# Sorting 65 instead of 60 edge groups ahead of the last convolution of a graph network

### Which function is being tuned?

```python
def _sage_conv(x, src, dst, W_l, b_l, W_r):          # layers 1 and 2
    agg = segment_sum(x[src], dst, num_segments=6250)
    agg = agg / max(cnt, 1)[:, None]
    return agg @ W_l + b_l + x @ W_r
h = relu(_sage_conv(x, ...)); h = relu(_sage_conv(h, ...))
x = layernorm(x + h @ W_out + b_out)

# the edge convolution
out = concat([x[row], edge_attr], axis=1)            # 206250 x 128
out = selu(out @ W1a + b1a) @ W1b + b1b
mean = segment_sum(out, col) / max(counts, 1)[:, None]
h = concat([x, mean, u[batch]], axis=1)
x = layernorm(x + selu(h @ W2a + b2a) @ W2b + b2b)
```

### What was edited?

Thirteen ranges of five groups are sorted instead of twelve, so 65 groups, and 137 instead of 142 are gathered. The five more are sorted in stage 1, where blocks 4, 8, 11, 12 and 13 now sort two groups each, the second placed by TensorE at count group 36 and slotted by VectorE at 44. With 65 groups there are 169 units instead of 156. In layer 2 ScalarE issues the load of a group one group earlier in the blocks that follow one with three groups. The counts of the last two blocks are not stored, since layer 2 takes them from SBUF. One sum of the final check is put in another PSUM bank.

```diff
@@ -69,7 +69,7 @@
 DEEP = 6
 
 RG = 5
-NR = 12
+NR = 13
 PG = RG * NR
 NEGC = NEG - PG
 CELL = 2 * P
@@ -79,18 +79,20 @@
 PRING = 5
 UNIT_RING = 3
 FIRST_SORT = 3
-IN_STAGE1 = NSB - FIRST_SORT
+TWO_IN = (4, 8, 11, 12, 13)
+STAGE1 = [0 if s < FIRST_SORT else 2 if s in TWO_IN else 1 for s in range(NSB)]
+SORTED_IN = [list(range(sum(STAGE1[:s]), sum(STAGE1[:s + 1]))) for s in range(NSB + 1)]
+IN_STAGE1 = sum(STAGE1)
 SOONER = IN_STAGE1 + 5
 FOUR_IN = (2, 5, 8, 11)
 LAYER2 = [4 if s in FOUR_IN else 3 for s in range(NSB)]
 FIRST = [PG - sum(LAYER2[s:]) for s in range(NSB + 1)]
 PLACES = {3: (1, 3, 6), 4: (0, 1, 3, 6)}
-FROM_SP = IN_STAGE1 + 4
-PLACE_AT = 16
-SLOT_AT = 32
+FROM_SP = IN_STAGE1 + 3
+PLACE_AT = (16, 36)
+SLOT_AT = (32, 44)
 END_PARTS = NSB - 3
 ENDS_IN = 16 * 2 * (END_PARTS + 2)
-TOTALS = 4 * -(-NEG // 4)
 
 
 def cell_tiles(r):
@@ -187,7 +189,7 @@
     wide_table = dram("overlapping_rows", [TROWS, WROWS * 2 * ROW], F32)
 
     firsts_d = dram("first_dst", [P, RPP], I16)
-    A_d = dram("counts_matrix", [NSB, P, SRC_BLOCKS * SBN], FP16)
+    A_d = dram("counts_matrix", [NSB - 2, P, SRC_BLOCKS * SBN], FP16)
     hp_d = dram("h1_parts", [3, NPAD, H], BF16)
     h1_d = dram("h1_rows", [NPAD, H], F32)
     p_d = dram("source_terms", [NPAD, F], F32)
@@ -541,7 +543,7 @@
             return cnt_ps[q % 2][:, 0:NCELL] if IN_STAGE1 <= q < SOONER else t_ps[:, SBN:SBN + NCELL]
 
         def sorted_in(s):
-            return [s - FIRST_SORT] if FIRST_SORT <= s < FIRST_SORT + IN_STAGE1 else []
+            return SORTED_IN[s]
 
         def fin_stage(h, stage):
             n = h - FIN_SLOT - stage
@@ -605,14 +607,14 @@
                     sp.dma_start(xm[:, 1 - half, :, :], by_node(x, s - 1)).then_inc(xm_in[1 - half], 16)
                 if s >= 2:
                     store_h(s - 2, half)
-                    load_group(s - 2)
+                    for q in sorted_in(s + 1) if s < NSB - 1 else range(IN_STAGE1, FROM_SP):
+                        load_group(q)
                     if s == FIRST_SORT + 1:
                         sp.wait_ge(pm_gone[0], 16 * EJ)
-                    if s - 2 < NR:
-                        blank(s - 2)
-                if s == NSB - 1:
-                    for q in range(s - 1, FROM_SP):
-                        load_group(q)
+                    for r in range(s - 2, s - 1 if s < NSB - 1 else NR):
+                        blank(r)
+                if s >= NSB - 2:
+                    return
                 sp.wait_ge(counts_moved, (s + 1) * SB_GROUPS + 2)
                 sp.dma_start(A_d[bass.ds(s, 1), :, :].rearrange("a p n -> (a p) n"), A_sb[:, half, :]).then_inc(A_stored[half], 16)
 
@@ -660,8 +662,8 @@
 
             sp.wait_ge(xT_ready, NSB - 1)
             load_hx(0, 0)
-            sp.wait_ge(A_stored[0], 16 * PAIRS)
-            sp.wait_ge(A_stored[1], 16 * PAIRS)
+            sp.wait_ge(A_stored[0], 16 * (PAIRS - 1))
+            sp.wait_ge(A_stored[1], 16 * (PAIRS - 1))
 
             def superblock2(s, half, at_before=None):
                 sp.wait_ge(agg2_ready, s)
@@ -1156,7 +1158,7 @@
                 if not isinstance(m, int) or m < NSB - 1:
                     act.wait_ge(hT_turned, m + 1)
                     act.activation(hTs[:, :], t_ps[:, 0:SBN], ACT.Copy).then_inc(hT_moved, 1)
-                if s is not None:
+                if s is not None and (s == 1 or LAYER2[s - 1] == 4):
                     load_group(FIRST[s] + 2)
                 act.wait_ge(h2_turned, m + 1)
                 act.activation(h2T, t2_ps[:, 0:SBN], ACT.Copy).then_inc(h2_moved, 1)
@@ -1173,8 +1175,7 @@
                 if s is not None:
                     load_group(FIRST[s] + 4)
                     move_agg2(s)
-                    if LAYER2[s] == 4:
-                        load_group(FIRST[s] + 5)
+                    load_group(FIRST[s] + 5)
 
             def move_agg2(s):
                 act.wait_ge(agg2_ready, s + 1)
@@ -1431,8 +1432,8 @@
                         turn_first(1)
                     if k == (LATE_TURN if known and s == 0 else 3 * BG) - 1 and (not known or s < NSB - 1):
                         turn_windows(s + 1)
-                    if k == PLACE_AT:
-                        for q in sorted_in(s):
+                    for q, at in zip(sorted_in(s), PLACE_AT):
+                        if k == at:
                             place_group(q)
                     if known and s == 0:
                         continue
@@ -1616,7 +1617,7 @@
             pe.wait_ge(base_made, 1)
             pe.matmul(t2_ps[:, 0:NEG], ones_r, base_f, start=True, stop=True).then_inc(bases_ready, 1)
 
-            pe.matmul(t2_ps[:, TOTALS:TOTALS + NR * NCELL], ones16[:, :], pm_total[:, :, :], start=True, stop=True, skip_group_check=True).then_inc(bases_ready, 1)
+            pe.matmul(v_ps[:, 0:NR * NCELL], ones16[:, :], pm_total[:, :, :], start=True, stop=True, skip_group_check=True).then_inc(bases_ready, 1)
             pe.wait_ge(chkB_made, 3)
             pe.matmul(t2_ps[0:1, 0:1], chk[:, 7:8], ones_c[:, :], start=True, stop=True).then_inc(chkB_sum, 1)
 
@@ -1893,15 +1894,16 @@
                 if not known or s < NSB - 2:
                     dve.wait_ge(fine_in, 16 * SETS * (s + 3))
                     find_windows(s + 2)
-                for q in sorted_in(s):
+                for i, (q, at) in enumerate(zip(sorted_in(s), SLOT_AT)):
                     sort_group(q)
-                    make_hot(s, half, begun, SLOT_AT)
-                    begun = SLOT_AT
-                    own_terms(s - 2)
+                    make_hot(s, half, begun, at)
+                    begun = at
+                    if i == 0:
+                        own_terms(s - 2)
                     slot_group(q)
                 if s >= 2 and not sorted_in(s):
-                    make_hot(s, half, begun, SLOT_AT)
-                    begun = SLOT_AT
+                    make_hot(s, half, begun, SLOT_AT[0])
+                    begun = SLOT_AT[0]
                     own_terms(s - 2)
                 make_hot(s, half, begun, SB_GROUPS)
 
@@ -2160,7 +2162,7 @@
             step(dve.tensor_reduce(chk_p[0:1, 0:1], base_off.rearrange("a r i -> a (r i)"), AX_X, ALU.add))
             full_flat = aggS[:, 0, 0:NR * NCELL]
             full_cells = full_flat.rearrange("p (r b) -> p r b", b=NCELL)
-            step(dve.scalar_tensor_tensor(full_cells, t2_ps[:, TOTALS:TOTALS + NR * NCELL].rearrange("p (r b) -> p r b", b=NCELL), 1.0 / P,
+            step(dve.scalar_tensor_tensor(full_cells, v_ps[:, 0:NR * NCELL].rearrange("p (r b) -> p r b", b=NCELL), 1.0 / P,
                                           pm_first[:, :, 1:NCELL + 1], ALU.mult, ALU.is_le))
             step(dve.tensor_reduce(chk_p[:, 1:2], full_flat, AX_X, ALU.add))
             step(dve.tensor_tensor(chk_p[0:1, 2:3], chk_p[0:1, 0:1], chk_p[0:1, 1:2], ALU.add))
```

### What does the profiler show before the change?

One profiled execution on the slowest core, in us unless ns is written; L12 is line 12 of the kernel. 1 busy time (PEld: TensorE's weight loads), 2 busy tenths in 40 slices (PEclk: granted clock), 3 DMA queues, 4 the chain that ended last, 5 costly groups with the idle time before them and its releaser, 6 DMA issues. The chain is left out here.

```text
span 2587.8 us, 53172 instructions
## 1 busy us (share of the span) xinstructions
PE 2099.7 (81%) x18808; PEld 1547.7 (60%) x18808; DVE 1593.5 (62%) x3209; ACT 1000.1 (39%) x2287; POOL 1827.1 (71%) x1859
## 2 busy tenths in 40 slices
PE   1899999999999999955887788887788788766753
PEld 1555555555555555535766676676676666656653
DVE  6889999994545555454655656565566555543433
ACT  3777787772000000023433334333333333332322
POOL 5535767646777777767777777777777777777775
PEclk9999999998999999966989998889899989986665
DMA  8368778769767878724333333333333333332212
GB/s 295 107 227 247 211 234 259 197 226 251 237 183 222 244 236 243 172 75 118 79 67 77 76 72 69 77 74 74 68 77 69 72 75 76 70 64 55 51 40 45
DMA packets 501618, 350.13 MB, mean 135 GB/s; under 512 B 378596, under 2 KB 452767, under 8 KB 497693
## 3 DMA queue, kind: packets, MB, share of 16 engines
q1 hardware_dynamic: 385571, 274.97, 37.6%
q0 software_dynamic: 54240, 57.27, 10.3%
q10 hardware_dynamic: 61562, 14.60, 3.1%
HBM read 201.07 MB, written 145.49 MB: 134 GB/s over the span
## 5 line engine op out<-in xcount | busy, mean ns | idle before, releaser
L985 POOL DMA_INDIRECT A_sb<-source_terms,src_cur x1132 | 1082.5, 956 | 345.2 <-issue 340.6
L936 POOL DMA_INDIRECT sorted_edges<-pm_row,pm_to x480 | 523.0, 1090 | 178.8 <-issue 137.6
L1870 DVE TENSOR_TENSOR arena<-iota_code,arena 128x2048 f16<-128x2048 f16 (+1 forms) x392 | 438.4, 1186 | 27.5 <-PE cnt_ps L1415 25.4
L1080 ACT ACTIVATE A_sb<-cnt_ps 128x392 f32 (+1 forms) x784 | 383.8, 498 | 125.1 <-PE cnt_ps L1415 84.4
L1544 PE MATMUL agg_ps<-A_sb,arena 128*128 128x448 f16 x1911 | 382.3, 358 | 0.0
L1415 PEld LDWEIGHTS cnt_ps<-arena 128*128 128x128 f16 x3136 | 190.5, 101 | 214.9 <-issue 167.9
L1415 PE MATMUL cnt_ps<-arena 128*128 128x98 f16 x3136 | 281.4, 214 | 31.8 <-ACT A_sb L1080 26.6
L1646 PE MATMUL agg_ps<-A_sb 128*65 128x48 f32 x2264 | 188.6, 245 | 140.9 <-DVE A_sb L2206 140.9
L2193 DVE TENSOR_TENSOR cnt_ps<-cnt_ps,A_sb 128x512 f32<-128x512 f32 (+1 forms) x142 | 98.2, 692 | 315.1 <-DMA A_sb<-source_terms,src_cur 305.5
L1544 PEld LDWEIGHTS agg_ps<-A_sb,arena 128*128 128x128 bf16 x1911 | 187.2, 99 | 167.7 <-issue 9.9
L1228 ACT ACTIVATE A_sb<-cnt_ps 128x512 f32<-128x512 f32 (+1 forms) x142 | 84.3, 594 | 490.4 <-DVE cnt_ps L2193 477.6
(11 more groups left out here) (308 smaller groups left out, 3425.5 us busy)
## 6 DMA issues: line engine op xcount, KB each, us to landing
counts_matrix<-A_sb SPq DMA_DIRECT2D x14, 5488.0 KB, 17.0
A_sb<-counts_matrix SPq DMA_DIRECT2D x12, 5488.0 KB, 18.9
arena<-in_edge_attr_dram SPq DMA_DIRECT2D x93, 256.0 KB
sorted_edges<-zrow SPq DMA_DIRECT2D x12, 1716.0 KB, 12.0
arena<-sorted_edges SPq DMA_DIRECT2D x156, 128.0 KB
A_sb<-source_terms,src_cur POOLq DMA_INDIRECT x1132
overlapping_rows<-A_sb SPq DMA_DIRECT2D x1, 13056.0 KB, 39.4
A_sb<-in_edge_attr_dram SPq DMA_DIRECT2D x48, 256.0 KB
```

What stands on the lines that cost most here:

```text
L936: pool.indirect_dma_start(out=sorted_d, out_offset=bass.IndirectOffsetOnAxis(ap=pm_to[:, k, j:j + 1], axis=0), in_=pm_row[:, k, j, :], in_ ...
L985: pool.indirect_dma_start(out=gath[k][:, j * F:(j + 1) * F], out_offset=None, in_=p_d, in_offset=bass.IndirectOffsetOnAxis(ap=src_cur[k][: ...
L1080: act.activation(Asb(half)[:, :, bass.ds((b * BG + k) * GROUP, GROUP)].rearrange("p b (w j) -> p b w j", j=PAIR), cnt_ps[k % 2][:, 0:SUB * ...
L1870: ins = dve.tensor_tensor(hot_rows[:, slots], iota_code[:, 0:n, :].unsqueeze(1).to_broadcast([P, AT_ONCE * SUB // 2, n, 2]), turned[:, bas ...
```

### How fast was the old version?

| | |
|---|---|
| profiled execution, time and span | 2589.51 us, 2587.8 us |
| TensorE (PE) busy | 2099.7 us, 81% |
| VectorE (DVE) busy | 1593.5 us, 62% |
| ScalarE (ACT) busy | 1000.1 us, 39% |
| GpSimd (POOL) busy | 1827.1 us, 71% |
| DMA | 350.13 MB, mean 135 GB/s |
| 750 to 1160 us (layer 2): PE idle until DVE's pm_scan (line 1981) | 14.7 us, 6 times |
| first and last scatter (line 936) | 209.4 and 1138.3 us |

### Did it help?

Faster: a run takes 1.8% less time than it did.

The changed kernel takes 2547.86 us (median of 4 runs, 2542.29 to 2550.35) against 2593.22 us before: ratio 0.9816, 95% interval 0.9802 to 0.9829, or 45 us less.

What follows compares the result with a forecast made beforehand. GpSimd's gathers were taken to bound the last convolution, from about 1150 us. The terms summed as 2593.5 - 50 + 5 + 15 - 4 - 1 = 2558 us; the stated prediction was 2559 us, range 2544 to 2579 us.

Steps and rivals of the forecast that it cites:

- 40 gathers fewer on GpSimd: Last convolution: five more sorted groups take 40 gathers of 1.26 us each off the bounding GpSimd queue, -50 us.
- The 13 more units: Last convolution: 13 more sorted units load TensorE, which has 18% to spare, and sometimes make gathers wait, +5 us.
- The feared rival: Last convolution: 1.6 units overrun 10.1 us, each of 107 slots about 0.7 us longer, 2638 us; slower: chance 0.03.
- Stage 1, put at +15 us: Stage 1: five sorts with slots cost VectorE 19.5 us, of which its slack hides perhaps 4, +15 us.
- The stores, put at -1 us: Two stores left out remove DMA traffic that no engine waits for, -1 us.
- Layer 2, put at -4 us: Layer 2: loads one group ahead may remove some of TensorE's few waits for the sort, -4 us; 44 groups stay.
- The backlog of GpSimd: Stage 1: 40 more scatters, 1.09 us each and their issue, fit GpSimd's waits at the price of a small backlog.

### Why was the prediction right, and which of its terms were not?

**The main cause: 40 gathers fewer on GpSimd, which sets the length of the edge convolution.** The forecast was that 40 gathers of 1.26 us each, -50 us, leave a queue that runs without rest, and that 5 us of it are lost again. The gathers took 1426.2 us from first to last before and 1380.5 us after. In all three kernels with 142 gathered groups it was 1426.2 to 1427.1 us, in all five with 137 groups 1376.9 to 1382.0 us, whatever else was changed. GpSimd's timeline of the kernel before at that place:

```profile
1702.80 0.94 POOL L985 DMA_INDIRECT A_sb<-source_terms,src_cur  x1 [0.30 <-issue]
1704.04 0.94 POOL L985 DMA_INDIRECT A_sb<-source_terms,src_cur  x1 [0.30 <-issue]
1705.29 0.94 POOL L985 DMA_INDIRECT A_sb<-source_terms,src_cur  x1 [0.30 <-issue]
```

One starts every 1.25 us, with nothing between them but the issue. The Trainium skill ("Perfetto Trace Analysis", section "GPSIMD Engine Instruction") advises to time GpSimd's instructions by the spacing of their starts and not by their reported duration. The trace agrees: 40 times the spacing of 1.25 us is 50 us, 40 times the duration of 0.94 us is 38, and the gathers' stretch became 45.7 us shorter.

**The 13 more units, put at +5 us: the mechanism was wrong.** The forecast let the 13 units of sorted tiles, which replace the gathered ones, load TensorE until it sometimes makes the gathers wait. The saving was indeed about 4 us short of 50, but with the 13 units left out of the changed kernel the gathers still took 1381.2 us against 1380.5 and the kernel 2548.6 us against 2547.9. That -50 and +5 add up to the measured -45.7 is luck. The shortfall is not the units'; a gather's median was 953 ns after against 947 before, and 947 again in the kernel with late loads (1376.9 us), which has all 169 units. What moves it by these 4 us stays open. The feared rival, a TensorE too slow for 1.6 units in the time of eight gathers, did not happen: between 1500 and 1700 us it was busy 165.0 of 200 us after, 164.9 before.

**Stage 1, put at +15 us: the price was right, the balance +9.** The forecast took 3.9 us of VectorE for each of five second groups, less a little slack. Measured from one of TensorE's transposes of x's rows to the next, one set to a block, blocks 4, 8, 11, 12 and 13 grew by 3.9, 5.4, 3.1, 2.4 and -0.1 us, together 14.7, but stage 1 ended only 9.1 us later. With the VectorE operations of the second groups alone added to the kernel before, it took 2610.3 us against 2595.5, 15 us more. Most of the difference between +15 and +9 is TensorE's granted clock, which was low elsewhere in the kernel before: 0.96 in block 2 (40.0 us, and 38.8 at 1.00 after) and 0.89 in the last 32 us of the stage, whose sums took 2.6 us less at 1.00 after. Block 13 of the kernel before, and the two-group blocks 12 and 13 after:

```profile
550.00:591.00 41.00, 39.59 (x362) 24.38 (x360) 35.54 (x48) 29.91 (x65) 19.54 (x14) 0.92 0.72 216
```

```profile
520.52:561.65 41.13, 36.97 (x370) 22.92 (x368) 40.19 (x61) 30.75 (x68) 31.18 (x24) 1.00 0.73 218
561.65:602.66 41.01, 36.80 (x366) 22.33 (x364) 39.83 (x60) 30.06 (x65) 31.20 (x22) 1.00 0.46 88
```

Before, that block had one group and a granted clock of 0.92 and was already 41 us long. After, it has two groups, a full clock, and is as long. In the kernel without extra sorts the same block, at a full clock and without its store, took 38.2 us. The clock also went the other way: block 8 after, at 0.92, took 44.2 us. So the 9 us are the price of VectorE less what the clock happened to give; no run here set the clock.

**The stores, put at -1 us because no engine waits for them: this step failed.** With the two stores put back into the changed kernel it took 2557.2 us, 9 us more, and the time from the last sums of layer 1 to the first of layer 2 went from 6.9 to 20.1 us. TensorE waited 9.9 us for the last block's x rows, which stood behind a store of 5488 KB in SyncE's queue, and then worked for 9.8 us at a granted clock of 0.50 where the changed kernel took 6.4 at 0.95. Of these 13.2 us layer 2's blocks gave 11.3 back. In the kernel before, the trace showed only 1.7 us of that wait, and with VectorE's work alone added to that kernel, stores and all, the gap was 6.6 us. So the stores alone do not make the long gap; it appeared in the two kernels that had them together with the extra groups, whose loads, scatters and last zero fill crowd that moment. Which of these it takes, no run shows.

**Layer 2, put at -4 us: the step was half right.** The forecast was that loads issued one group earlier take away some of TensorE's waits for the sort. They did, but another wait took their place, and the two traces show -1.4 us in its blocks. What early loads are worth depends on the rest: 14 us with the stores in (2571.2 to 2557.2), about 4 us, not resolved, without them (2551.9 to 2547.9). The backlog of GpSimd, which the forecast called small and gave no price, is the likely reason. Its scatters of the groups between the layers began at 626.4 us after and at 607.1 before, and from there it was short of slots for only 6.3 us (25.4 before). Of the 626.4, the last 5.6 us are a wait that the forecast did not have, for the zero fill of the last ranges of the sorted edges:

```profile
626.41 1.01 POOL L938 DMA_INDIRECT sorted_edges<-pm_row,pm_to  x1 [5.61 <-DMA sorted_edges<-zrow]
```

With the loads early GpSimd seems to set the pace of layer 2 as well: from 780 to 980 us it was busy 76.5 and 76.9 us of each 100, as in the gathers (151.6 of 200), where the kernel before had 74.3 and 73.4. ScalarE, which issues the loads, then waits for the scatters, and TensorE for ScalarE (18.7 us), where TensorE had waited for the sort.

**The sum.** The forecast was 2559 us, 11 us above the measured 2547.9. In the traces, gathers and units came to -45.7 us (forecast -45), stage 1 to +9.1 (+15), the gap to -4.0 (-1 for the stores) and layer 2's blocks to -1.4 (-4). So the total came near by its largest term, and by one pair of errors that cancelled. The parts do not add up: by the medians the sorts alone give 22 us, stores and loads alone 13, all together 45. With the extra sorts in, taking out the stores and issuing the loads early is worth 23 us; without them it is worth 13.

### What carries over to other kernels?

Work taken out of a queue that issues without rest was worth nearly its full start-to-start spacing (45.7 of 50 us), and the work that TensorE got in exchange showed no cost in a stage where it was busy 82%. Work put into another stage was paid at the price of the engine that is busiest there, here VectorE at 95%. Before calling a transfer free because no engine waits for it, look at what stands behind it in its queue, and at what the same change adds around it. A gap on one engine costs less than its length when another one, here GpSimd with its scatters, keeps working through most of it: of 13.2 us of gap, layer 2's blocks gave 11.3 back.

### What did the runs show of the hardware that was not expected?

- A granted clock of 0.92 in a block of stage 1 costs it about 2.8 us. The kernel without extra sorts, block 7 and block 8 with the same work in both:

```profile
316.03:354.87 38.84, 37.02 (x367) 22.63 (x365) 37.39 (x55) 30.75 (x68) 27.48 (x18) 1.00 0.77 230
354.87:396.53 41.66, 39.83 (x367) 24.97 (x365) 38.25 (x55) 30.80 (x68) 23.80 (x18) 0.92 0.71 214
```

  In single traces such blocks fell in different places (13 before, 8 after, 5 with 13 units fewer, and three of them, 2, 7 and 9, with VectorE's work added), also where TensorE had been busy 95% just before. Three of them weigh as much as two sorts, so a difference of 3 us between two traces in this stage can be the clock alone.
- In the edge convolution from 1500 to 1700 us the granted clock rose from 0.91 to 0.97 when the units became denser. TensorE did 1938 matmuls after and 1816 before in the same 165 us of busy time, so the added work took no added busy time.
- A scatter of GpSimd in stage 1 is spaced by about 2.0 us:

```profile
393.38 1.72 POOL L936 DMA_INDIRECT sorted_edges<-pm_row,pm_to  x1 [0.30 <-issue]
395.40 1.72 POOL L936 DMA_INDIRECT sorted_edges<-pm_row,pm_to  x1 [0.30 <-issue]
```

  Its median duration over the whole kernel is 958 ns. What it meets on VectorE tells the two apart. Scatters of block 4 after, and VectorE's compares over the same time:

```profile
252.79 1.08 POOL L938 DMA_INDIRECT sorted_edges<-pm_row,pm_to  x1 [0.30 <-issue]
254.18 1.76 POOL L938 DMA_INDIRECT sorted_edges<-pm_row,pm_to  x1 [0.30 <-issue]
...
262.31 0.96 POOL L938 DMA_INDIRECT sorted_edges<-pm_row,pm_to  x1 [0.30 <-issue]
```

```profile
253.03 8.15 DVE L1871 TENSOR_TENSOR arena<-iota_code,arena 128x2048 f16<-128x2048 f16 x8
```

  In stage 1 after, the 82 scatters that lay under these compares for over 90% of their time took 1.71 us in the median, and the 28 that met them for under 10% of it 0.96. In layer 2, where these compares are absent, the median is 0.96 too and none took over 1.6 us. A second group in a block took 13.5 to 14.6 us of GpSimd in four of the blocks and 10.2 in the fifth, and so added to the backlog. The Trainium skill ("SBUF — State Buffer", section "Who interferes with whom") says that a VectorE instruction with two inputs in SBUF contends with a GpSimd instruction that reads SBUF. The compare has two such inputs, and the trace agrees in the numbers above; no run here took the compares away to prove it.
